# Attention denominators: GpSimd sums the whole first and almost the whole fourth query block, and the last block of all is split differently

## Chip, core and metric

The kernel runs on one core of one Trainium2 chip. The metric is device time in microseconds (us) of one execution; the runs of the kernel before gave 3556.69, 3558.69 and 3559.23 us, median 3558.69.

## The reference

One transformer block with adaptive layer norm, on x of shape (4, 2048, 512), all in float32. Shifts, scales and gates come from a conditioning vector:

```python
mod = (_silu(L0_c) @ L0_wmod).reshape(L0_c.shape[0], 6, 1, -1)
sa, ca, ga, sb, cb, gb = (mod[:, 0], mod[:, 1], ...)
h = _layernorm(x) * (1 + ca) + sa
x = x + ga * attention(h)          # 16 heads of 32, causal softmax, latent keys and values, rotary part of 32
h = _layernorm(x) * (1 + cb) + sb
x = x + gb * ffn(h)                # r = sigmoid(xr @ W_r.T), k = relu(xk @ W_k.T)**2, out = r * (k @ W_v.T)
```

xr and xk mix each token with the one before it. The part that matters here is the softmax of the attention: every query row needs the sum of its exponentials (the denominator), and the weighted values are divided by it.

## The kernel before

There are three stages one after the other: `projection` (queries, keys, values into scratch in memory), `attention`, `feedforward`. The attention works through 16 units (`NU`): a unit `u` is one batch and a group of four heads (`GH` = 4). In a unit the 2048 queries are four blocks `j` = 0 to 3 of 512 queries (`CH`), and block `j` has `STEPS[j]` = 4, 8, 12, 16 steps `i` of 128 keys: 40 steps a unit, 640 in all, written out one by one (no loop is left at run time). The last four steps of a block lie on the causal diagonal and are 512, 384, 256 and 128 queries wide. Block 0 is called the first block below and block 3 the fourth; the last block is the fourth block of unit 15.

A step goes through the engines so:

- TensorE computes the scores of four heads (`scores`, two matmuls each, lines L1222 and L1223) into one of three banks of PSUM.
- ScalarE takes the exponential (`exponentials`, L1062) into one of five buffers `probs` (`RING` = 5). Before step t+5 writes a buffer again, ScalarE waits until the weighted values of step t are done, and its sum, if GpSimd makes it.
- GpSimd clears the part above the diagonal (`clear_future`, L1142), on diagonal steps only, and adds the step's probabilities into a running sum of 128x2048 (`add`: L1158 and L1159 for the first two steps of a block together, L1162 after that).
- TensorE multiplies the probabilities with the values into `ps_o` (`weighted_values`, L1229), two steps at a time and two to three steps late (`LAG` = 2, `over_two_steps`, on odd steps).

The denominators have two ways. The table `SHARE_OF` has a letter for each step of a block: at G, GpSimd adds the step to `sum_g`; at T, TensorE multiplies its probabilities by a column of ones into `ps_d` directly (the second call of `over_keys` in `weighted_values`). At the end of the block `close_denominators` multiplies `sum_g` by ones into `ps_d` as well. It waits for GpSimd's last add of the block, and since TensorE runs its instructions in order, everything behind it waits too. `CLOSE_AT` puts it two steps after the block's last step (four in the second and third block). If a block's letters end in T and the closing isn't put later, `CLOSES_FIRST` puts it ahead of the last two weighted values, otherwise behind them. VectorE then inverts `ps_d` (L1111) and scales the output (L1115).

`pool_order` writes GpSimd's order: adds in the order of steps, and the clears at the places that `CLEAR_AHEAD` names, as pairs (step cleared, step whose add it stands before).

Between these parts of a unit, TensorE also computes the row maxima of the unit after it, in pieces of up to 512 columns (`maximum`, L1206), which VectorE reduces (L1098, L1101). `deal` spreads some 160 pieces over the steps, after a count of TensorE's work in each pair of steps (`streams`), in which a step with T counts twice. Unit 15 has no unit after it, and its last block therefore has no pieces.

When the attention is over, the last output is stored, all engines meet, and `feedforward` starts. Its first VectorE instruction zeroes a tile `h2` (L1400).

Of the kernel before, what the change touches and what calls it, by code (L numbers as in the profile page):

```python
# [23 lines left out]
NB, T, D = 4, 2048, 512  # L24
NH, HD, DR = 16, 32, 32
DC = 128
CH = 512
NCH = NB * T // CH
TCH = T // CH
# [4 lines left out]
NU = NG * NB  # L34
# [92 lines left out]
def projection(nc, keep, dram, scratch, prj, ops):  # L127

    with ExitStack() as ctx:
# [422 lines left out]
        def _(pe):  # L552
# [105 lines left out]
            for n in range(0, NCH - 1):  # L658
# [14 lines left out]


LAG = 2
SHARE_OF = ("GGTT", "GGGGGGGG", "GGGGGGGGTGGT", "GGGGGGTGGGGGTGGT")
CLEAR_AHEAD = (((0, 0), (1, 1), (2, 1), (3, 2)),
# [3 lines left out]
CLOSE_LATER = (0, 2, 2, 0)  # L681
CLOSES_FIRST = [owners[-1] == "T" and not later for owners, later in zip(SHARE_OF, CLOSE_LATER)]
OPENED_BY_SUM = ["T" not in (owners.rstrip("T") if first else owners) for owners, first in zip(SHARE_OF, CLOSES_FIRST)]

# [4 lines left out]
    return CH - max(0, s - FIRST[j] - TB * j) * P  # L689


def sums_made():

    made, read_by = [], {}
    for j, owners in enumerate(SHARE_OF):
        mine = [i for i, o in enumerate(owners) if o == "G"]
        if j == 0:
            made.append((j, "head"))
        for n, i in enumerate(mine):
            if n:  # L700
                made.append((j, i))
            read_by[j, i] = len(made) + (n == 0)
    return made, read_by
# [148 lines left out]
def attention(nc, keep, scratch, ops, dram):  # L852


    with ExitStack() as ctx:
# [27 lines left out]
        sum_added = sem("sum_added")  # L883
# [21 lines left out]
        assert NSTEP % RING == 0  # L905

        MADE, READ_BY = sums_made()

        def heads_ready(u, s, hh):

# [5 lines left out]

        def summed(u, j, i):

            return len(MADE) * (u + 1) + READ_BY[j, i]

        def denominators_ready(u, j):

# [5 lines left out]
        STEP_OF = [(u, j, i) for u in range(NU) for j in range(TCH) for i in range(STEPS[j])]  # L928
# [2 lines left out]

        def owner(t):

            _, j, i = STEP_OF[t]
            return SHARE_OF[j][i]

        def turned(u, j):

# [191 lines left out]
        def _(pool):  # L1130
# [32 lines left out]

            def body(u):
                for j in range(TCH):
                    mine = [n for n, o in enumerate(SHARE_OF[j]) if o == "G"]
                    for what, i in pool_order(j):
                        if what == "clear" and i >= TB * j:
                            wait_alone(pool, probs_ready, heads_ready(u, FIRST[j] + i, GH - 1), pool_mark)
                            clear_future(u, j, i)  # L1170
                        if what == "add" and i in mine[1:]:
                            add(u, j, i, mine)
# [5 lines left out]
        def _(pe):  # L1178
# [56 lines left out]
            def weighted_values(u, j, i):  # L1235
# [9 lines left out]
                if i == TB * j:  # L1245
                    pe.wait_ge(v_in[j], 16 * u + 16)
                last = over_keys(ps_o, lambda hh: v[:, i // TB, i % TB, hh * HD:(hh + 1) * HD], probs[s % RING],
                                 start=(i == 0), stop=(i == STEPS[j] - 1), c0=c0)
                if SHARE_OF[j][i] == "T":
                    first = not OPENED_BY_SUM[j] and i == SHARE_OF[j].index("T")  # L1250
                    if first:
                        pe.wait_ge(o_ready, TCH * u + j + 1)
                    last = over_keys(ps_d, ones, probs[s % RING], start=first, stop=(CLOSES_FIRST[j] and i == STEPS[j] - 1), c0=c0)
                last.then_inc(pv_done, 1)

            def close_denominators(u, j):
                opens = OPENED_BY_SUM[j]
                if opens:
                    pe.wait_ge(o_ready, TCH * u + j + 1)
                pe.wait_ge(sum_added, summed(u, j, SHARE_OF[j].rindex("G")))  # L1260
                last = over_keys(ps_d, ones, sums[j % 2], start=opens, stop=not CLOSES_FIRST[j])
                last.then_inc(closed, 1)

# [22 lines left out]
def feedforward(nc, keep, dram, scratch, out, ops):  # L1286


    with ExitStack() as ctx:
# [107 lines left out]
        def _(dve):  # L1397
            dve.sem_inc(x1_copied, 1)
            dve.sem_inc(y_ready, 1)
            dve.memset(h2[:], 0.0).then_inc(carry_ready, 1)  # L1400

            def output_weight_low(c):
                dve.wait_ge(wo_hi, c + 1)
# [403 lines left out]
```

## Time and profile before

| | |
|---|---|
| median of three runs | 3558.69 us |
| profiled execution, its own time | 3560.19 us |
| its span, first to last instruction | 3558.5 us |
| TensorE (PE) busy | 3488.7 us, 98% |
| GpSimd (POOL) busy | 2668.1 us, 75% |
| VectorE (DVE) busy | 2552.5 us, 72% |
| ScalarE (ACT) busy | 1801.0 us, 51% |
| mean granted TensorE clock | 0.992 of full |

The profile is of one execution. Busy is the time in which an engine has at least one instruction running; the ends of matmuls are modelled. The shares are means over three stages with different limits; the attention takes the span from about 450 to 2794 us.

### The profile page before, as it was taken

What the parts mean: (1) busy time and instruction counts of PE and PEld (TensorE: products, weight loads), DVE (VectorE), ACT (ScalarE), POOL (GpSimd) and SP (SyncE); (2) the same over time, 40 slices, a digit from 0 to 9 for tenths busy, and PEclk for the clock granted to TensorE, in tenths of its full rate; (3) what the DMA queues carried; (4) which work ended last, traced back from release to release, by engine and by line L of the source; (5) the groups of instructions that cost most, each with busy time, mean ns of one, the idle gap of its engine ahead of it and who ended that gap; (6) DMA issues with size and microseconds to landing.
All of it is one profiled execution on the core that took longest, in us unless ns stands there. A gap on an engine that the chain in (4) does not pass through costs nothing. (4 is left out here: it accounts for less than half of the span.)

```text
span 3558.5 us, 54217 instructions
## 1 busy us (share of the span) xinstructions
PE 3488.7 (98%) x19552; PEld 2413.4 (68%) x19552; DVE 2552.5 (72%) x5361; ACT 1801.0 (51%) x3423; POOL 2668.1 (75%) x1194
## 2 busy tenths in 40 slices
PE   8999989999999999999999999999999699999999
PEld 4777756666666666666666666666665488888887
DVE  6777777787877877777778777787774466666665
ACT  2333335555556565555565555655556344434343
POOL 2333259889889898898988988989889556666665
PEclk9999999999999999999999999999999799999999
DMA  5789763453543634626446355363461212111120
GB/s 206 272 280 323 267 149 87 113 140 81 119 113 84 156 82 102 148 70 137 97 103 140 84 116 126 71 158 84 104 156 37 74 60 71 62 70 71 72 71 36
DMA packets 232757, 426.59 MB, mean 120 GB/s; under 512 B 25380, under 2 KB 26916, under 8 KB 232488
## 3 DMA queue, kind: packets, MB, share of 16 engines
q1 hardware_dynamic: 232424, 423.10, 44.1%
q8 instruction: 155, 2.54, 0.3%
q14 instruction: 114, 0.93, 0.1%
q10 hardware_dynamic: 64, 0.02, 0.0%
HBM read 300.86 MB, written 121.65 MB: 119 GB/s over the span
## 5 line engine op out<-in xcount | busy, mean ns | idle before, releaser
L1062 ACT ACTIVATE att_probs<-att_ps_s 128x512 f32<-128x512 f32 (+3 forms) x2560 | 1308.9, 535 | 905.9 <-PE att_ps_s L1223 809.0
L1162 POOL TENSOR_TENSOR att_sum_g<-att_sum_g,att_probs 128x2048 f32<-128x2048 f32 (+3 forms) x400 | 1624.2, 4060 | 50.4 <-ACT att_probs L1062 7.6
L1098 DVE TENSOR_REDUCE att_piece_max<-att_ps_m 128x1 f32<-128x512 f32 x1520 | 963.9, 680 | 284.4 <-PE att_ps_m L1206 282.0
L1222 PE MATMUL att_ps_s<-att_q_a,att_k_a 128*128 128x512 f32 (+3 forms) x2560 | 950.8, 375 | 12.9 <-DMA att_k_b<-s_kr_hi 8.1
L1223 PE MATMUL att_ps_s<-att_q_b,att_k_b 65*128 65x512 f32 (+3 forms) x2560 | 932.2, 367 | 0.0
L1206 PE MATMUL att_ps_m<-att_k_a,att_q_a 128*128 128x512 f32 (+3 forms) x1808 | 652.4, 385 | 1.6 <-DVE att_piece_max L1098 0.9
L1101 DVE CUSTOM_DVE_ANT_0 att_ps_m<-att_ps_m,mask_qk 128x128 f32<-128x128 f32 x1008 | 476.4, 512 | 220.9 <-PE att_ps_m L1206 207.5
L1222 PEld LDWEIGHTS att_ps_s<-att_q_a,att_k_a 128*128 128x128 f32 x2560 | 485.4, 190 | 130.5 <-issue 37.1
L1229 PE MATMUL att_ps_o<-att_probs,att_v 128*32 128x512 f32 (+3 forms) x5120 | 546.3, 535 | 4.1 <-POOL att_probs L1142 4.1
L1223 PEld LDWEIGHTS att_ps_s<-att_q_b,att_k_b 65*128 65x128 f32 x2560 | 484.2, 189 | 66.7
L1206 PEld LDWEIGHTS att_ps_m<-att_k_a,att_q_a 128*128 128x128 f32 x1808 | 338.6, 189 | 223.0 <-DVE att_piece_max L1098 79.5
L1159 POOL TENSOR_TENSOR att_sum_g<-att_probs 128x1536 f32<-128x1536 f32 (+1 forms) x64 | 276.5, 4321 | 64.0 <-ACT att_probs L1062 64.0
L1229 PEld LDWEIGHTS att_ps_o<-att_probs,att_v 128*32 128x32 f32 x5120 | 137.3, 109 | 272.7 <-issue 188.3
L1111 DVE RECIPROCAL att_ps_d<-att_ps_d 128x128 f32<-128x128 f32 x256 | 232.1, 935 | 65.1 <-PE att_ps_d L1229 65.1
L1142 POOL TENSOR_SCALAR_AFFINE_SELECT att_probs<-att_probs 128x512 f32<-128x512 f32 x256 | 159.3, 635 | 146.9 <-ACT att_probs L1062 146.7
L1206 PE MATMUL att_ps_m<-att_k_next,att_q_a 128*128 128x128 f32 (+1 forms) x720 | 255.1, 380 | 0.0
L1206 PEld LDWEIGHTS att_ps_m<-att_k_next,att_q_a 128*128 128x128 f32 x720 | 133.0, 190 | 80.2 <-issue 40.7
L1417 DVE TENSOR_TENSOR ffn_x<-ffn_ps_ffn,ffn_gate 128x512 f32<-128x512 f32 x64 | 44.2, 691 | 173.6 <-PE ffn_ps_ffn L63 173.6
L1578 ACT ACTIVATE ffn_act_f<-ffn_relu 128x512 f32<-128x512 f32 x64 | 40.5, 632 | 248.9 <-DVE ffn_relu L1490 248.9
L1101 DVE DVE_READ_ACCUMULATOR2_ANT att_piece_max<- 128x1 f32 x1008 | 143.4, 142 | 0.0
L523 POOL TENSOR_TENSOR prj_h_lo<-prj_h_f,prj_h_hi 128x512 fp32r<-128x512 f32 x64 | 83.0, 1328 | 78.6 <-ACT prj_h_hi L460 78.6
L1553 ACT CAST att_q_a<-ffn_ps_t 128x512 fp32r<-128x512 f32 x128 | 75.3, 588 | 128.5 <-DVE ffn_ps_t L1458 127.5
(190 smaller groups left out, 4940.9 us busy)
## 6 DMA issues: line engine op xcount, KB each, us to landing
att_q_a<-s_q_hi SPq DMA_DIRECT2D x128, 256.0 KB, 6.0
att_q_a<-s_qr_hi SPq DMA_DIRECT2D x128, 256.0 KB, 6.8
prj_x_sb<-in_x_dram SPq DMA_DIRECT2D x16, 1024.0 KB, 5.9
s_q_hi<-prj_q_hi SPq DMA_DIRECT2D x16, 1024.0 KB, 4.2
s_q_lo<-prj_q_lo SPq DMA_DIRECT2D x16, 1024.0 KB, 5.4
s_k_hi<-prj_k_hi SPq DMA_DIRECT2D x16, 1024.0 KB, 4.5
s_k_lo<-prj_k_lo SPq DMA_DIRECT2D x16, 1024.0 KB, 7.0
s_v<-prj_v_sb SPq DMA_DIRECT2D x16, 1024.0 KB, 9.0
```

Of the source, the lines that this page charges most:

```text
L523: pool.tensor_tensor(h[1][:, c, :], h_f[:, c, :], as_f32(h[0][:, c, :]), ALU.subtract).then_inc(hlo_ready, 1)
L1062: act.activation(probs[t % RING][:, hh, c0:CH], ps_s[(GH * t + hh) % SBANKS][:, c0:CH], ACT.Exp, scale=SCALE).then_inc(probs_ready, 1)
L1098: dve.tensor_reduce(top, ps_m[:, bank, :], AX_X, ALU.max).then_inc(piece_taken, 1)
L1101: dve.tensor_tensor_reduce(ps_m[:, bank, 0:width], ps_m[:, bank, 0:width], keep["mask_qk"][:, CH - width:CH], 1.0, MASKED, ALU.add, ALU.ma ...
L1111: dve.reciprocal(cols, cols).then_inc(rden_ready, 1)
L1142: pool.affine_select(out=at, in_=at, compare_op=ALU.is_ge, fill=0.0, base=0, pattern=[[0, GH], [1, P]], channel_multiplier=-1).then_inc(cl ...
L1159: pool.tensor_tensor(sum_g[:, :, c0:CH], first[:, :, c0:CH], new, ALU.add).then_inc(sum_added, 1)
L1162: pool.tensor_tensor(sum_g[:, :, c0:CH], sum_g[:, :, c0:CH], new, ALU.add).then_inc(sum_added, 1)
L1206: mm(ps_m[:, bank, 0:width], q_a[j][:, hh, r * P:(r + 1) * P], keys, start=True, stop=True).then_inc(piece_ready, 1)
L1222: mm(out[:, c0:CH], k_a[:, hh, i * P:(i + 1) * P], q_a[j][:, hh, c0:CH], start=True, stop=False)
L1223: last = mm(out[:, c0:CH], k_b[:, hh, i * P:(i + 1) * P], q_b[low_queries(u, j)][0:2 * HD + 1, hh, c0:CH], start=False, stop=True)
L1229: last = mm(out[hh * HD:(hh + 1) * HD, c0:CH], stat(hh), mov[:, hh, c0:CH], start=start, stop=stop, skip_group_check=True)
```

## The change

Tables: the first block goes from GGTT to GGGG; the fourth from GGGGGGTGGGGGTGGT to GGGGGGTGGGGGGGGG, so that its seventh step alone stays with TensorE. In the first block each clear stands directly ahead of its own step's add. The last block of the last unit gets letters of its own, GGTGGTGGTGGGTTTT, with seven T. As no block's letters in `SHARE_OF` end in T without a later closing any more, `CLOSES_FIRST` is false everywhere: the closings of the first and of the fourth block stand behind the last two weighted values. `streams` counts fewer T, so `deal` also moves some maxima pieces. In the feedforward the zeroing of `h2` is cut to one column of each of four groups.

```diff
 LAG = 2
-SHARE_OF = ("GGTT", "GGGGGGGG", "GGGGGGGGTGGT", "GGGGGGTGGGGGTGGT")
-CLEAR_AHEAD = (((0, 0), (1, 1), (2, 1), (3, 2)),
+SHARE_OF = ("GGGG", "GGGGGGGG", "GGGGGGGGTGGT", "GGGGGGTGGGGGGGGG")
+CLEAR_AHEAD = (((0, 0), (1, 1), (2, 2), (3, 3)),
                ((4, 4), (5, 4), (6, 5), (7, 5)),
                ((8, 7), (9, 7), (10, 8), (11, 8)),
                ((12, 12), (13, 13), (14, 14), (15, 14)))
+SHARE_LAST = "GGTGGTGGTGGGTTTT"
 CLOSE_LATER = (0, 2, 2, 0)
...
+def owners_of(u, j):
+
+    return SHARE_LAST if (u, j) == (NU - 1, TCH - 1) else SHARE_OF[j]
...
-                if SHARE_OF[j][i] == "T":
-                    first = not OPENED_BY_SUM[j] and i == SHARE_OF[j].index("T")
+                if owners_of(u, j)[i] == "T":
+                    first = not OPENED_BY_SUM[j] and i == owners_of(u, j).index("T")
...
-                pe.wait_ge(sum_added, summed(u, j, SHARE_OF[j].rindex("G")))
+                pe.wait_ge(sum_added, summed(u, j, owners_of(u, j).rindex("G")))
                 last = over_keys(ps_d, ones, sums[j % 2], start=opens, stop=not CLOSES_FIRST[j])
...
-            dve.memset(h2[:], 0.0).then_inc(carry_ready, 1)
+            dve.memset(h2[:, :, CH:CH + 1], 0.0).then_inc(carry_ready, 1)
```

What it does to the order on the engines. GpSimd (lines are 8 higher in the changed kernel), from the end of a fourth block to the first block of the next unit; `128x2048` is a step of full width, `128x4x384`, `128x4x256` and `128x4x128` are the narrower ones. Before:

```order
L1162 TENSOR_TENSOR att_sum_g<-att_sum_g,att_probs 128x2048 x9
L1142 AFFINE_SELECT att_probs<-att_probs 128x4x128 x2
L1162 TENSOR_TENSOR att_sum_g<-att_sum_g,att_probs 128x4x384
L1142 AFFINE_SELECT att_probs<-att_probs 128x4x128 x2
L1162 TENSOR_TENSOR att_sum_g<-att_sum_g,att_probs 128x4x256
L1142 AFFINE_SELECT att_probs<-att_probs 128x4x128 x3
L1158 COPY att_sum_g<-att_probs 128x4x128
L1159 TENSOR_TENSOR att_sum_g<-att_probs 128x4x384
L1142 AFFINE_SELECT att_probs<-att_probs 128x4x128
```

The same place in the changed kernel, from the first clear of the fourth block on:

```order
L1150 AFFINE_SELECT att_probs<-att_probs 128x4x128
L1170 TENSOR_TENSOR att_sum_g<-att_sum_g,att_probs 128x2048
L1150 AFFINE_SELECT att_probs<-att_probs 128x4x128
L1170 TENSOR_TENSOR att_sum_g<-att_sum_g,att_probs 128x4x384
L1150 AFFINE_SELECT att_probs<-att_probs 128x4x128 x2
L1170 TENSOR_TENSOR att_sum_g<-att_sum_g,att_probs 128x4x256
L1170 TENSOR_TENSOR att_sum_g<-att_sum_g,att_probs 128x4x128
L1150 AFFINE_SELECT att_probs<-att_probs 128x4x128 x2
L1166 COPY att_sum_g<-att_probs 128x4x128
L1167 TENSOR_TENSOR att_sum_g<-att_probs 128x4x384
L1150 AFFINE_SELECT att_probs<-att_probs 128x4x128
L1170 TENSOR_TENSOR att_sum_g<-att_sum_g,att_probs 128x4x256
```

Two adds are new in the fourth block (2048 and 4x128) and two in the first (4x256, and a 4x128 that follows the rows shown, behind its clear).

TensorE, around the closing of a fourth block (`ps_d<-sum_g`; `32x512 x4` is four heads), before and then changed:

```order
L1229 MATMUL att_ps_d<-att_sum_g,ones 32x512 x4
L1229 MATMUL att_ps_o<-att_probs,att_v 32x256 x4
L1229 MATMUL att_ps_o<-att_probs,att_v 32x128 x4
L1229 MATMUL att_ps_d<-att_probs,ones 32x128 x4
L1206 MATMUL att_ps_m<-att_k_a,att_q_a 128x384
```

```order
L1237 MATMUL att_ps_o<-att_probs,att_v 32x256 x4
L1237 MATMUL att_ps_o<-att_probs,att_v 32x128 x4
L1237 MATMUL att_ps_d<-att_sum_g,ones 32x512 x4
L1214 MATMUL att_ps_m<-att_k_a,att_q_a 128x256
L1230 MATMUL att_ps_s<-att_q_a,att_k_a 128x256
```

The closing moves behind the two weighted values, and the T of the 128 wide step is gone. Around a first block's closing the rows change in the same way: the T of 256 and of 128 are gone. Counted over such rows of a unit, the maxima pieces between the closing of a first block and that of the fourth block of the same unit go from 65664 to 66432 columns, and those from there to the next first block's closing from 4480 to 3712.

GpSimd's adds in the last block, up to the end of the stage, before and then changed:

```order
L1159 TENSOR_TENSOR att_sum_g<-att_probs 128x2048
L1162 TENSOR_TENSOR att_sum_g<-att_sum_g,att_probs 128x2048 x9
L1142 AFFINE_SELECT att_probs<-att_probs 128x4x128 x2
L1162 TENSOR_TENSOR att_sum_g<-att_sum_g,att_probs 128x4x384
L1142 AFFINE_SELECT att_probs<-att_probs 128x4x128 x2
L1162 TENSOR_TENSOR att_sum_g<-att_sum_g,att_probs 128x4x256
```

```order
L1167 TENSOR_TENSOR att_sum_g<-att_probs 128x2048
L1170 TENSOR_TENSOR att_sum_g<-att_sum_g,att_probs 128x2048 x7
L1150 AFFINE_SELECT att_probs<-att_probs 128x4x128 x4
```

Ten adds of full width become eight, and the two narrower ones go to TensorE.

## Rows read from the trace of the kernel before

**Rows 1.** Windows (length; busy PE, PEld, DVE, ACT, POOL; granted clock; DMA): a unit, the last block.

```profile
1506.88:1650.92 144.04, 144.04 (x900) 92.92 (x896) 109.19 (x253) 84.36 (x164) 128.73 (x46) 1.00 0.48 110
...
2723.10:2787.50 64.40, 52.69 (x320) 25.95 (x318) 4.08 (x5) 30.71 (x65) 59.44 (x18) 0.89 0.04 15
```

**Rows 2.** Timeline of GpSimd, units 6 to 8: start, length, instructions, [idle before <-releaser].

```profile
1362.85 4.58 POOL L1159 TENSOR_TENSOR att_sum_g<-att_probs 128x2048 f32<-128x2048 f32 x1 [3.59 <-ACT att_probs L1062]
...
1437.28 42.51 POOL L1162 TENSOR_TENSOR att_sum_g<-att_sum_g,att_probs 128x2048 f32<-128x2048 f32 x9
...
1506.88 4.58 POOL L1159 TENSOR_TENSOR att_sum_g<-att_probs 128x2048 f32<-128x2048 f32 x1 [3.59 <-ACT att_probs L1062]
...
1624.06 1.22 POOL L1142 TENSOR_SCALAR_AFFINE_SELECT att_probs<-att_probs 128x512 f32<-128x512 f32 x2
1625.36 3.48 POOL L1162 TENSOR_TENSOR att_sum_g<-att_sum_g,att_probs 128x1536 f32<-128x1536 f32 x1
...
1650.92 4.59 POOL L1159 TENSOR_TENSOR att_sum_g<-att_probs 128x2048 f32<-128x2048 f32 x1 [3.59 <-ACT att_probs L1062]
1655.82 4.59 POOL L1162 TENSOR_TENSOR att_sum_g<-att_sum_g,att_probs 128x2048 f32<-128x2048 f32 x1 [0.31 <-ACT att_probs L1062]
```

**Rows 3.** GpSimd's groups by shape, unit 7 (count, busy, mean ns, idle before).

```profile
L1162 POOL TENSOR_TENSOR att_sum_g<-att_sum_g,att_probs 128x2048 f32<-128x2048 f32 x18 | 82.6, 4591 | 2.8 <-ACT att_probs L1062 0.8
...
L1162 POOL TENSOR_TENSOR att_sum_g<-att_sum_g,att_probs 128x1024 f32<-128x1024 f32 x3 | 7.1, 2379 | 0.3
...
L1162 POOL TENSOR_TENSOR att_sum_g<-att_sum_g,att_probs 128x512 f32<-128x512 f32 x1 | 1.3, 1284 | 0.1
```

**Rows 4.** The same view of the last block.

```profile
L1162 POOL TENSOR_TENSOR att_sum_g<-att_sum_g,att_probs 128x2048 f32<-128x2048 f32 x9 | 41.1, 4565 | 1.3
```

**Rows 5.** Timeline of TensorE from the end of unit 7 into unit 8.

```profile
1637.99 1.06 PE L1229 MATMUL att_ps_d<-att_sum_g,ones 128*32 128x512 f32 x8
1638.87 0.83 PE L1229 MATMUL att_ps_o<-att_probs,att_v 128*32 128x256 f32 x16
...
1639.86 0.45 PE L1206 MATMUL att_ps_m<-att_k_a,att_q_a 128*128 128x384 f32 x1
...
1650.37 1.06 PE L1229 MATMUL att_ps_d<-att_sum_g,ones 128*32 128x512 f32 x8
1651.25 0.61 PE L1229 MATMUL att_ps_o<-att_probs,att_v 128*32 128x256 f32 x8
...
1652.66 0.50 PE L1206 MATMUL att_ps_m<-att_k_a,att_q_a 128*128 128x512 f32 x1
1653.00 0.40 PE L1222 MATMUL att_ps_s<-att_q_a,att_k_a 128*128 128x512 f32 x1
1653.24 0.40 PE L1223 MATMUL att_ps_s<-att_q_b,att_k_b 65*128 65x512 f32 x1
```

**Rows 6.** Timeline of ScalarE in the last block.

```profile
2741.26 4.03 ACT L1062 ACTIVATE att_probs<-att_ps_s 128x512 f32<-128x512 f32 x8 [1.87 <-PE att_ps_s L1223]
2747.15 4.03 ACT L1062 ACTIVATE att_probs<-att_ps_s 128x512 f32<-128x512 f32 x8 [1.86 <-PE att_ps_s L1223]
2753.91 4.03 ACT L1062 ACTIVATE att_probs<-att_ps_s 128x512 f32<-128x512 f32 x8 [2.73 <-PE att_ps_s L1223]
...
2766.70 1.37 ACT L1062 ACTIVATE att_probs<-att_ps_s 128x256 f32<-128x256 f32 x4 [3.00 <-POOL att_sum_g L1162]
```

**Rows 7.** Timeline of TensorE at the end of the last block.

```profile
2776.52 1.93 PE L1229 MATMUL att_ps_o<-att_probs,att_v 128*32 128x512 f32 x8 [4.15 <-POOL att_probs L1142]
```

**Rows 8.** Timeline of VectorE from the attention into the feedforward.

```profile
2787.55 3.40 DVE L1111 RECIPROCAL att_ps_d<-att_ps_d 128x128 f32<-128x128 f32 x4 [48.70 <-PE att_ps_d L1229]
...
2794.84 1.77 DVE L1400 MEMSET ffn_h<- 128x2052 f32 x1 [3.17 <-PEq L855]
```

**Rows 9.** Timeline of GpSimd at the start of the feedforward.

```profile
2794.99 6.68 POOL L1610 TENSOR_TENSOR ffn_att_lo<-raw_att,ffn_att_hi 128x512 fp32r<-128x512 f32 x4 [10.93 <-ACT ffn_att_hi L1590]
```

More of the change, by code:

```diff
@@ L689, in step_width, with sums_made @@
     return CH - max(0, s - FIRST[j] - TB * j) * P
-def sums_made():
+def owners_of(u, j):
+    return SHARE_LAST if (u, j) == (NU - 1, TCH - 1) else SHARE_OF[j]
+def sums_made(u=0):
     made, read_by = [], {}
-    for j, owners in enumerate(SHARE_OF):
+    for j in range(TCH):
+        owners = owners_of(u, j)
         mine = [i for i, o in enumerate(owners) if o == "G"]
@@ L907, in attention @@
         MADE, READ_BY = sums_made()
+        READ_LAST = sums_made(NU - 1)[1]
         def heads_ready(u, s, hh):
@@ L917, in summed @@
         def summed(u, j, i):
-            return len(MADE) * (u + 1) + READ_BY[j, i]
+            return len(MADE) * (u + 1) + (READ_LAST if u == NU - 1 else READ_BY)[j, i]
         def denominators_ready(u, j):
@@ L932, in owner @@
         def owner(t):
-            _, j, i = STEP_OF[t]
-            return SHARE_OF[j][i]
+            u, j, i = STEP_OF[t]
+            return owners_of(u, j)[i]
         def turned(u, j):
@@ L1165, in body @@
                 for j in range(TCH):
-                    mine = [n for n, o in enumerate(SHARE_OF[j]) if o == "G"]
+                    mine = [n for n, o in enumerate(owners_of(u, j)) if o == "G"]
                     for what, i in pool_order(j):
```

## The prediction

> **What bounds the kernel now.** I read the windows of the attention first. In a unit TensorE is busy for the whole 144.04 us; GpSimd has 128.73 busy, VectorE 109.19, ScalarE 84.36 [rows 1]. So TensorE sets the pace of a unit. Then GpSimd's timeline, to see how close it stands behind. The period is the distance between equal instructions: the first add of the second block starts at 1506.88 and again at 1650.92, 144.04 apart, and each time it has waited 3.59 us for ScalarE [rows 2]. That is where GpSimd has caught up; I call it the anchor. From there it runs almost without a rest to the add of the fourth block's twelfth step: 1437.28 + 42.51 = 1479.79, which is 116.94 after that unit's anchor at 1362.85 [rows 2]. The only wait of note on that stretch is 0.31 at the second add. A full add takes 4.59 us [rows 3]. So all of GpSimd's slack lies at the seam: the end of the fourth block and the first block of the next unit, the two places that the change fills.
>
> The last block is another case. It has no maxima pieces, TensorE is busy for 52.69 of 64.40 us, GpSimd for 59.44 [rows 1], and ScalarE and TensorE wait for GpSimd by name: 3.00 us before an exponential [rows 6], 4.15 before the weighted values [rows 7]. There GpSimd is the bound, and VectorE's inversion, the store and the next stage follow directly [rows 8].
>
> **What is taken from TensorE.** A group over four heads of 512 columns takes 0.88 us (1637.99 to 1638.87) [rows 5]. Per unit the T steps of 512 and 128 in the fourth block and of 256 and 128 in the first go, 1024 columns. The four groups behind the first block's closing, two of values and two of T, take 1.41 (1651.25 to 1652.66) [rows 5]; by columns half of that, 0.70, is T. The 512 is 0.88 and the 128 in the group 1638.87 to 1639.86 (0.99, of 256, 128 and 128 columns [rows 5]) is about 0.3. Together 1.9 us a unit. If nothing waits, that is the gain.
>
> **What is given to GpSimd.** Adds of 2048, 512, 1024 and 512 elements: 4.59 + 1.28 + 2.38 + 1.28 = 9.5 us [rows 3], some 0.1 more each for the hand-over (18 full adds have 2.8 idle before them [rows 3]). The idle time is 144.0 - 128.7 = 15.3 [rows 1]; it fits, by 4 to 5 us. The trace thus says that five times the time may be moved onto GpSimd free of charge. The Trainium skill speaks against it: "GPSIMD Engine Reference", section 4.1 (Engine selection), has elementwise adds on a tile made by VectorE, GpSimd being about twice as slow. No run here shows an add of VectorE to compare; by that rule alone the 9.5 us would be a loss in each unit, 15 x (9.5 - 1.9) = 114 us slower if GpSimd set the pace, which is the case of the fourth rival below.
>
> **Where GpSimd's order meets TensorE.** The closing of the fourth block needs GpSimd's last add, which is now two adds further on, and TensorE stands still until it comes. I work it out from the anchor A.
>
> GpSimd: twelfth step's add done at A + 116.9, or 116.7 since the 0.31 wait at the second add goes when TensorE is ahead there. Then clear 0.61 and hand-over 0.08 (1624.06 + 1.22 = 1625.28 against 1625.36 [rows 2]), add 4.59, clear 0.6, hand-over, add of 1536 3.48, two clears 1.2, add 2.38, gap 0.14, add 1.28: 14.3 us. Last add done at A + 131.0, the closing can start at 131.05.
>
> TensorE before: from the first block's closing to the fourth's is 144.04 - (1650.37 - 1637.99 = 12.38) = 131.66, and the first block's closing starts 0.55 before the anchor (1650.37 against 1650.92) [rows 2, 5]. Now: the closing stands behind its two values (0.70), so at A + 0.15. Of the 131.66, the four groups behind the closing go (1.41), and the T of 512 (0.88); the values of 256 and 128 that now stand ahead of the fourth block's closing come in (0.66 for 384 columns); the pieces grow by 768 columns, 0.24 for 512 [rows 5], 0.36. That gives 130.39: TensorE is at the closing at A + 130.54 and waits 0.5 us.
>
> From there to the next first block's closing: 12.38, less 0.99 (values and T now ahead of or gone from it), plus 0.70, less 0.36 for pieces: 11.73. The next anchor, 0.15 earlier, is at A + 131.05 + 11.73 - 0.15 = A + 142.63. The period falls by 1.4 us. GpSimd then has the first block to do: from A + 131.0 four clears, a copy and adds of 3.5, 2.38 and 1.28, 10.3 us with hand-overs, so it is done at 141.3, 1.3 before the anchor: still no bound. The first block's closing at A' + 0.15 doesn't wait either.
>
> Fifteen periods at 1.4: 21 us. What I know least is the tail of 14.3: no row shows a clear directly ahead of a full add. Its bounds are no hand-over (13.9) and 0.3 each (15); with them the gain runs from 1.8 to 0.7 a period, 27 to 10 us. I take 14.3 since the hand-over of 0.08 is that of a clear and an add in this very block.
>
> **The last block.** ScalarE's bursts of eight exponentials start 5.89 us apart without a T between them and 6.76 with one (2741.26, 2747.15, 2753.91) [rows 6]: that is the pace of TensorE with ScalarE, 0.87 for a T. With T at the third, sixth and ninth step, and none at the seventh, the bursts start at 2742.13, 2748.89, 2754.78 and 2761.54; the next, of 512 and 384, takes some 3.7 for exponentials (by columns from 4.03) and 1.87 for the values after, so 256 and 128 follow at 2767.1. GpSimd has eight full adds instead of ten and the narrow ones, each 4.57 + 0.14 [rows 4]; the last is done near 2767.6, the four clears at 2770.3, about 1 us before each is asked for. The exponentials end at 2769.8, and TensorE has values and T of 512, 384, 256 and 128 columns and the closing left, 3072 columns, 5.2 us. The closing is done near 2774.9; VectorE's inversion, at 2787.55 before [rows 8], starts 12.6 us earlier. The block also starts 0.3 earlier, since the last unit's first block loses its T (0.7) and 0.4 goes into pieces. So 12.9. From below: should GpSimd still hold ScalarE up, 8; from above, if narrow steps go faster, 15.
>
> **The zeroing.** 1.77 us at 2794.84 [rows 8] become about nothing. But the first matmul group also needs GpSimd's four subtractions, which end at 2801.67 [rows 9], and the cast for the next weight waits for them too. I take 0.1 (bounds 0 and 1.7).
>
> **Sum.** 21 + 12.9 + 0.1 = 34. The profiled execution took 3560.2, of which 3558.5 are its span and 1.7 lie around it; 3560.2 - 34 = 3526.2. The median of the runs is 1.5 below the profiled execution, so I say 3525.
>
> **Rivals.**
> - No wait at the closing: GpSimd comes in time, the full 1.9 a unit is kept. 15 x 1.9 + 13 = 41.5, time 3517. For it: 0.5 us is all that is missing. Chance 0.15.
> - The wait eats most of the gain: each 0.1 us that the tail is longer costs 1.5 us in all. With the tail at 15.2 the period falls by 0.5, time 3539; at 15.7 by nothing, 3546. For it: the pieces that leave the seam may have stood in gaps where TensorE waited for ScalarE anyway, so 0.36 isn't all won. Chance 0.15.
> - The last block gives half only (GpSimd or VectorE's inversion of the block before holds the new first T at its third step): 3560 - 21 - 6 - 1.5 = 3532. Chance 0.1.
> - Slower: GpSimd becomes the bound of the unit. Its work between anchors is 141.3; up to 142.6 that costs nothing, and from 144.9 on (141.3 + 2.5%) the fifteen periods lose more than the last block wins. With adds 5% longer the cycle is 148.3, 15 x 4.3 - 13 = 51 slower, 3611. Longer they would be if VectorE's work beside them held them up. The rows speak against it: 4591 ns with VectorE busy 109 of 144 us [rows 1, 3], 4565 with 4 of 64 [rows 1, 4]. [...] Chance 0.07.
> - The moved pieces undo it: a closing or a turn that comes late lets TensorE wait at each seam for as long as was won, and the last block wins less; within 0.2%. Chance 0.05.
>
> **Numbers.** The forecast itself has 0.48, with a range of its own of 3519 to 3533. The range that takes in the first three rivals is 3512 to 3546. A measurement of this kernel tells some 0.2%, 7 us, from no change. Faster than 3551.6: 0.48 + 0.15 + 0.15 + 0.1 = 0.88; same 0.05; slower 0.07.
>
> **What would show it.** In the profile after, the period between equal adds should be near 142.6. TensorE's closing of the fourth block should name GpSimd as releaser, with about half a microsecond; GpSimd's wait before the second block's first add should shrink from 3.59 to about 1.3. In the last block no exponential should wait for GpSimd, and VectorE's last inversion should start some 34 us earlier than 2787.55. A period of 142.1 would speak for the first rival, above 143.5 for the second, an anchor without a wait for the fourth. The prediction is wrong altogether if full adds get longer than 4.6 us once they run without a rest.

## The result, and the profile after

The changed kernel takes 3524.37 us, median of four runs (3523.06 to 3526.95), against 3557.84 of the kernel before in the same comparison: ratio 0.9908, interval 0.9893 to 0.9923. That is 0.9% or 33 us faster, and the interval stays clear of 1. The forecast was 3525.

The head of the page of the profile after: the span and the busy time of each engine.

```profile
span 3524.8 us, 53405 instructions
PE 3450.0 (98%) x19088; PEld 2395.2 (68%) x19088; DVE 2556.9 (73%) x5361; ACT 1802.9 (51%) x3423; POOL 2799.4 (79%) x1252
```

GpSimd has 131 us more to do than before and TensorE 39 less. The windows of one unit and of the last block of the changed kernel, columns as in [rows 1]:

```profile
1497.72:1640.41 142.69, 141.78 (x868) 91.84 (x864) 109.56 (x253) 84.47 (x164) 138.18 (x50) 1.00 0.48 111
2702.90:2754.60 51.70, 51.68 (x356) 26.41 (x352) 4.08 (x5) 31.21 (x66) 45.16 (x15) 1.00 0.06 22
```

The unit is 1.35 shorter than in [rows 1], and GpSimd is busy for 138.18 of it instead of 128.73. TensorE now stands still for 0.91. TensorE is busy all through the last block's window. From the block's first score to VectorE's inversion it is 51.72 us (from 2702.93), where it was 64.77 (2722.78 to 2787.55); the window of the last block in [rows 1] begins 0.3 behind that score.

GpSimd's timeline from one anchor to the next, which answers to [rows 2]:

```profile
1354.96 4.60 POOL L1167 TENSOR_TENSOR att_sum_g<-att_probs 128x2048 f32<-128x2048 f32 x1 [1.22 <-ACT att_probs L1070]
...
1429.25 42.55 POOL L1170 TENSOR_TENSOR att_sum_g<-att_sum_g,att_probs 128x2048 f32<-128x2048 f32 x9
1471.76 0.63 POOL L1150 TENSOR_SCALAR_AFFINE_SELECT att_probs<-att_probs 128x512 f32<-128x512 f32 x1
1472.47 4.59 POOL L1170 TENSOR_TENSOR att_sum_g<-att_sum_g,att_probs 128x2048 f32<-128x2048 f32 x1
...
1482.37 3.82 POOL L1170 TENSOR_TENSOR att_sum_g<-att_sum_g,att_probs 128x1024 f32<-128x1024 f32 x2
...
1497.72 4.60 POOL L1167 TENSOR_TENSOR att_sum_g<-att_probs 128x2048 f32<-128x2048 f32 x1 [1.21 <-ACT att_probs L1070]
```

The period is 142.76 here. The twelfth add ends 116.84 after the anchor (1471.80 - 1354.96), the last add at 1486.19, which is 131.23 after it: a tail of 14.4. The wait at the anchor has gone from 3.59 to 1.21. The full adds still take 4.59.

TensorE's timeline at the closing of that unit's fourth block and of the next first block:

```profile
1484.26 0.86 PE L1237 MATMUL att_ps_o<-att_probs,att_v 128*32 128x256 f32 x16
1486.24 1.06 PE L1237 MATMUL att_ps_d<-att_sum_g,ones 128*32 128x512 f32 x8 [1.12 <-POOL att_sum_g L1170]
...
1497.17 0.86 PE L1237 MATMUL att_ps_o<-att_probs,att_v 128*32 128x256 f32 x16
1497.85 1.04 PE L1237 MATMUL att_ps_d<-att_sum_g,ones 128*32 128x512 f32 x8
```

The closing starts 0.05 behind GpSimd's last add and has waited for it. The first block's closing, 0.13 behind its anchor, has not. In the view of waits the new one stands first among TensorE's (us in total, times, longest):

```profile
PE att_ps_d L1237 <- POOL att_sum_g L1170: 16.1, 15, 1.4
```

It is there once in each of fifteen units, 1.07 us on average.

ScalarE in the last block of the changed kernel, which answers to [rows 6]:

```profile
2708.76 4.03 ACT L1070 ACTIVATE att_probs<-att_ps_s 128x512 f32<-128x512 f32 x8
...
2734.98 4.03 ACT L1070 ACTIVATE att_probs<-att_ps_s 128x512 f32<-128x512 f32 x8 [1.87 <-PE att_ps_s L1231]
2741.75 3.65 ACT L1070 ACTIVATE att_probs<-att_ps_s 128x512 f32<-128x512 f32 x8 [2.74 <-PE att_ps_s L1231]
2747.19 1.74 ACT L1070 ACTIVATE att_probs<-att_ps_s 128x256 f32<-128x256 f32 x6 [1.79 <-PE att_ps_s L1231]
```

No exponential waits for GpSimd any more; those that wait, wait for TensorE's scores. VectorE from there into the feedforward, which answers to [rows 8], and GpSimd at the same place [rows 9]:

```profile
2754.65 3.40 DVE L1119 RECIPROCAL att_ps_d<-att_ps_d 128x128 f32<-128x128 f32 x4 [35.64 <-PE att_ps_d L1237]
...
2761.51 0.06 DVE L1408 MEMSET ffn_h<- 128x4 f32 x1 [2.74 <-PEq L862]
2762.57 6.42 DVE L1412 TENSOR_TENSOR att_k_a<-raw_w_o,att_k_a 128x512 fp32r<-128x512 f32 x4 [0.99 <-ACT att_k_a L1599]
```

```profile
2762.10 6.34 POOL L1618 TENSOR_TENSOR ffn_att_lo<-raw_att,ffn_att_hi 128x512 fp32r<-128x512 f32 x4 [11.70 <-ACT ffn_att_hi L1598]
```

The last inversion starts 32.9 us earlier than at 2787.55. Where they come from can be added up from the anchors. The anchor of unit 0 stands at 486.25 (before 486.61): 0.36, which says nothing, as that place lies between 480.2 and 487.2 in the twelve kernels below, at 483.4 in the one that has the old tables ahead of the last block. From it to the anchor of unit 15 it was 2659.24 - 486.61 = 2172.63 and is 2639.61 - 486.25 = 2153.36: 19.27. From there to the last inversion it was 128.31 and is 115.04: 13.27. From the inversion to the end of the span it was 770.95 and is 770.15: 0.80. Together 33.7, the difference of the two spans.

### The profile page after: what moved, and what is told of

Read it like the earlier page. It is cut to its first block and busy times, and to the rows that moved or that the text cites. A ratio compares the mean times of both kernels' runs of the same rounds, so it can differ in the third digit from the quotient of the medians.

```text
span 3524.8 us, 53405 instructions
## 1 busy us (share of the span) xinstructions
PE 3450.0 (98%) x19088; PEld 2395.2 (68%) x19088; DVE 2556.9 (73%) x5361; ACT 1802.9 (51%) x3423; POOL 2799.4 (79%) x1252
## 5 line engine op out<-in xcount | busy, mean ns | idle before, releaser
L1170 POOL TENSOR_TENSOR att_sum_g<-att_sum_g,att_probs 128x2048 f32<-128x2048 f32 (+3 forms) x458 | 1757.5, 3837 | 53.8 <-ACT att_probs L1070 3.8
L1231 PE MATMUL att_ps_s<-att_q_b,att_k_b 65*128 65x512 f32 (+3 forms) x2560 | 931.3, 368 | 0.0
L1214 PE MATMUL att_ps_m<-att_k_a,att_q_a 128*128 128x512 f32 (+3 forms) x1808 | 644.1, 380 | 1.5 <-DVE att_piece_max L1106 1.0
L1231 PEld LDWEIGHTS att_ps_s<-att_q_b,att_k_b 65*128 65x128 f32 x2560 | 484.0, 189 | 64.9
L1109 DVE DVE_READ_ACCUMULATOR2_ANT att_piece_max<- 128x1 f32 x1008 | 143.4, 142 | 0.0
```

Of the source, the lines that this page charges most:

```text
L1109: dve.tensor_tensor_reduce(ps_m[:, bank, 0:width], ps_m[:, bank, 0:width], keep["mask_qk"][:, CH - width:CH], 1.0, MASKED, ALU.add, ALU.ma ...
L1170: pool.tensor_tensor(sum_g[:, :, c0:CH], sum_g[:, :, c0:CH], new, ALU.add).then_inc(sum_added, 1)
L1214: mm(ps_m[:, bank, 0:width], q_a[j][:, hh, r * P:(r + 1) * P], keys, start=True, stop=True).then_inc(piece_ready, 1)
L1231: last = mm(out[:, c0:CH], k_b[:, hh, i * P:(i + 1) * P], q_b[low_queries(u, j)][0:2 * HD + 1, hh, c0:CH], start=False, stop=True)
```

## The experiments

Each edit is given against the changed kernel. The period is the mean over units 1 to 14, from the anchors of units 1 and 15: before 144.04 ((2659.24 - 642.66) / 14), changed 142.78 ((2639.61 - 640.71) / 14). `deal` counts a kernel's own letters and so places the pieces anew, unless it says otherwise. All ratios are to the kernel before, with 95% intervals. With a block's letters go the place of its closing and, in the first block, the order of its clears; no run takes these apart. Each kernel has one profile; how far two profiles of the same units differ can be seen twice: 144.04 and 144.01 for the units of before, 142.78 and 142.68 for those of the changed kernel.

### The last block alone

```diff
-SHARE_OF = ("GGGG", "GGGGGGGG", "GGGGGGGGTGGT", "GGGGGGTGGGGGGGGG")
-CLEAR_AHEAD = (((0, 0), (1, 1), (2, 2), (3, 3)),
+SHARE_OF = ("GGTT", "GGGGGGGG", "GGGGGGGGTGGT", "GGGGGGTGGGGGTGGT")
+CLEAR_AHEAD = (((0, 0), (1, 1), (2, 1), (3, 2)),
```

> The tables of the kernel before for all blocks, and only the new letters of the last block (and the short zeroing). If the last block is a part of its own, worth what two adds fewer and the missing waits give there, the period stays at 144.0 us, VectorE's last inversion starts about 13 us earlier than 2787.55, and the time is 3544 (3542 to 3547). If the last block's gain hangs on the order of the closing, which stands ahead of the last values again here, it is 8 us or less: 3549 or more.

3546.96 us (3543.34 to 3548.04), ratio 0.9968 [0.9956, 0.9980]; period 144.01. From unit 15's anchor to the inversion 115.17. By the medians the last block and the zeroing are worth 10.6 us by themselves, at the lower edge of what I expected; by the trace the block alone is worth 13.1 (128.31 - 115.17). The rest is the units'. The closing stands ahead of the last values again here, so the gain doesn't hang on that.

### The last block with the old letters

```diff
-SHARE_LAST = "GGTGGTGGTGGGTTTT"
+SHARE_LAST = "GGGGGGTGGGGGTGGT"
```

> The changed kernel with the old letters in the last block. If the parts add up: periods of 142.7 and an end as before, 3524.4 + 13 = 3537 (3535 to 3540). If the seven T matter little because the closing stands last now, below 3530.

3533.89 us (3532.79 to 3537.78), ratio 0.9935 [0.9922, 0.9947], 1 us under the range that I expected; period 142.68, from the anchor to the inversion 126.57. With these letters 11.5 of the 13.3 are gone. The other 1.7 lie behind GpSimd's last add, which is done 124.7 after the anchor (before 124.8): from there to the inversion it is 1.9 instead of 3.5, since the closing stands last now. With the new letters the place of the closing is worth next to nothing (115.17 and 115.04). The timeline of ScalarE in this kernel's last block:

```profile
2746.48 1.36 ACT L1070 ACTIVATE att_probs<-att_ps_s 128x256 f32<-128x256 f32 x4 [2.99 <-POOL att_sum_g L1170]
2751.14 0.61 ACT L1070 ACTIVATE att_probs<-att_ps_s 128x128 f32<-128x128 f32 x3 [3.29 <-POOL att_sum_g L1170]
```

The waits for GpSimd of [rows 6] are back. So the mechanism of the last block is shown from both sides.

### The first block alone, the fourth block alone

```diff
-SHARE_OF = ("GGGG", "GGGGGGGG", "GGGGGGGGTGGT", "GGGGGGTGGGGGGGGG")
+SHARE_OF = ("GGGG", "GGGGGGGG", "GGGGGGGGTGGT", "GGGGGGTGGGGGTGGT")
```

> The changed kernel with the old letters of the fourth block; first block and last block as changed. GpSimd's tail behind the fourth block is the old one, so no wait at its closing; the first block gives its T of 256 and 128 columns, 0.7 us a unit: period 143.35, time 3544 - 10.5 = 3534 (3531 to 3537). If GpSimd's longer first block held anything up, the period would stay at 144.0 and the time at 3544.

3538.28 us (3534.79 to 3541.51), ratio 0.9945 [0.9932, 0.9957]; period 143.71, not 143.35.

```diff
-SHARE_OF = ("GGGG", "GGGGGGGG", "GGGGGGGGTGGT", "GGGGGGTGGGGGGGGG")
-CLEAR_AHEAD = (((0, 0), (1, 1), (2, 2), (3, 3)),
+SHARE_OF = ("GGTT", "GGGGGGGG", "GGGGGGGGTGGT", "GGGGGGTGGGGGGGGG")
+CLEAR_AHEAD = (((0, 0), (1, 1), (2, 1), (3, 2)),
```

> The changed kernel with the old letters and clears of the first block; fourth and last block as changed. GpSimd's last add comes 131.4 after the anchor, the closing waits for it; from there 11.4 to the next first closing, 0.55 ahead of the anchor: period 143.4, time 3544 - 10 = 3534 (3531 to 3538). If the wait at the closing cost nothing, the fourth block's full 1.2 us would show: period 142.85, time 3526.

3542.49 us (3540.71 to 3544.67), ratio 0.9957 [0.9944, 0.9969]; period 143.92, not 143.4. Both parts alone gave less than I expected, 0.33 and 0.12 instead of 0.7 and 0.6, and together less than the 1.26 of the whole change. Both were misses. But each also had pieces of its own, and this is what the next runs were made for.

### The new letters with the pieces of before

```diff
-        own += GH * step_width(s) * (2 if SHARE_OF[j][s - FIRST[j]] == "T" else 1)
+        own += GH * step_width(s) * (2 if ("GGTT", "GGGGGGGG", "GGGGGGGGTGGT", "GGGGGGTGGGGGTGGT")[j][s - FIRST[j]] == "T" else 1)
```

> The changed kernel with the maxima pieces dealt by the old letters, so that 768 columns of pieces stay in the seam. If the closing of the fourth block is held by GpSimd, TensorE only waits longer there (1.6 instead of 1.25) and the pieces behind the closing cost their 0.36: period 143.06, time 3530 (3527 to 3532). If the place of the pieces doesn't matter, 3524.

3532.75 us (3530.12 to 3533.68) against 3559.07, ratio 0.9922 [0.9908, 0.9936]; period 143.31. That is above the range that I expected. GpSimd's last add stays at 131.16 after the anchor, but from the closing to the next first closing it takes 12.17 us instead of 11.6. So the pieces are worth 0.5 a unit within this change, more than the 0.36 that I gave them. And TensorE's wait at the closing, where I expected 1.6, is shorter than the changed kernel's 1.07, not longer:

```profile
PE att_ps_d L1237 <- POOL att_sum_g L1170: 10.7, 14, 1.0
```

That is 0.76 on average, and 0.72 in most units. With the 768 columns taken back to the seam, TensorE reaches the closing 0.3 later than in the changed kernel. What the pieces win ahead of the closing is hidden in the changed kernel, since TensorE then waits for GpSimd anyway.

### The pieces alone

The line of the last experiment, with the changed kernel's letters in it as constants; `SHARE_OF` and `CLEAR_AHEAD` as before.

```diff
-SHARE_OF = ("GGGG", "GGGGGGGG", "GGGGGGGGTGGT", "GGGGGGTGGGGGGGGG")
-CLEAR_AHEAD = (((0, 0), (1, 1), (2, 2), (3, 3)),
+SHARE_OF = ("GGTT", "GGGGGGGG", "GGGGGGGGTGGT", "GGGGGGTGGGGGTGGT")
+CLEAR_AHEAD = (((0, 0), (1, 1), (2, 1), (3, 2)),
...
-        own += GH * step_width(s) * (2 if SHARE_OF[j][s - FIRST[j]] == "T" else 1)
+        own += GH * step_width(s) * (2 if ("GGGG", "GGGGGGGG", "GGGGGGGGTGGT", "GGGGGGTGGGGGGGGG")[j][s - FIRST[j]] == "T" else 1)
```

> The letters, the clears of the first block and the place of the closings are those of the kernel before; only the maxima pieces lie as in the changed kernel, and the last block has its new letters. If the pieces act only by shortening TensorE's way from the fourth block's closing to the next first block's, nothing is won without the letters, since the rest of the unit gets longer by as much: period 144.0, time 3546. If the new places of the pieces are worth something in themselves: period 143.5, time 3538.

3532.95 us (3530.36 to 3534.19), ratio 0.9928 [0.9914, 0.9942]; period 143.14. This is the surprise of the study. Not one letter is changed ahead of the last block, no add is moved to GpSimd, the number of columns is the same, and the period falls by 0.90: more than my higher expectation. Two anchors of GpSimd in this kernel, 143.20 apart:

```profile
1500.18 4.58 POOL L1167 TENSOR_TENSOR att_sum_g<-att_probs 128x2048 f32<-128x2048 f32 x1 [3.07 <-ACT att_probs L1070]
...
1643.38 4.60 POOL L1167 TENSOR_TENSOR att_sum_g<-att_probs 128x2048 f32<-128x2048 f32 x1 [3.09 <-ACT att_probs L1070]
```

TensorE's timeline at the two closings:

```profile
1631.00 1.07 PE L1237 MATMUL att_ps_d<-att_sum_g,ones 128*32 128x512 f32 x8
...
1642.82 1.06 PE L1237 MATMUL att_ps_d<-att_sum_g,ones 128*32 128x512 f32 x8
```

From closing to closing it is 11.82, against 12.38 in [rows 5]: 0.56 less. The rest of the unit, to which the 768 columns went, did not get longer by 0.36 but shorter by 0.34. The distance from a step's first score to that of the next (by the first matmul of line L1223, now L1231) shows where, in us in unit 7, for the steps whose number of pieces changed:

```text
step (from 0)    1     4     16    38    39    |  6     15    17    29    36
pieces before    5     6     1     4     4     |  1     2     4     0     5
pieces now       4     5     0     3     3     |  2     3     5     1     6
us before        4.35  3.04  2.11  1.96  4.97  |  1.99  5.26  4.86  3.93  2.62
us now           4.00  2.62  1.91  1.59  4.45  |  2.21  5.48  5.07  4.18  2.94
difference      -0.35 -0.42 -0.20 -0.37 -0.52  | +0.22 +0.22 +0.21 +0.25 +0.32
```

A piece that leaves a step at the seam (38 and 39 at the end of the fourth block, 1 and 4 at the start of the next unit; all but 4 are narrow) gives back 0.35 to 0.52. One that is put in elsewhere costs 0.2 to 0.3, and the one that leaves step 16 gives back 0.20. (The widths of the pieces in a step change too, so this is no price of one piece.) Steps 38 and 39 lie ahead of the fourth block's closing, which is why that part got shorter too.

### Each block's letters with the changed kernel's pieces

The first and the fourth block alone again, with the constant line of "The pieces alone".

> First block GGGG, fourth block as before, with the pieces of the changed kernel. The same letters with pieces dealt for them gave 143.75. If the letters of the first block are worth their 0.7 us and the other 0.4 were lost to the pieces: period 143.35, time 3533. If the pieces have no part in it: 143.75, 3539.

3521.90 us (3519.57 to 3522.04), ratio 0.9897 [0.9883, 0.9911]; period 142.53, below both expectations. It is 1.18 below the same letters with pieces of their own. The first block's letters are worth 0.61 over the pieces alone, near the 0.70 of the sum. The fourth block's closing starts at 1482.95 in this kernel and waits for nothing.

> Fourth block with its seventh step alone at T, first block as before, with the pieces of the changed kernel. The same letters with pieces dealt for them gave 143.97, GpSimd's twelfth add being 0.6 us later than in the changed kernel. If the pieces did that: period 143.4, time 3534, twelfth add done 116.8 after the anchor. If the letters of the fourth block are worth nothing while the first block stays: 143.9, 3541.

3531.63 us (3530.78 to 3532.64), ratio 0.9926 [0.9912, 0.9940]; period 143.24. Half a hit: the time is better than with its own pieces, but the period is 0.1 above that of the pieces alone, and the twelfth add is done 117.3 after the anchor instead of 116.8, as GpSimd has waited 0.5 for ScalarE on the way. Its view of waits says why nothing is won:

```profile
PE att_ps_d L1237 <- POOL att_sum_g L1170: 12.9, 15, 1.1
```

TensorE waits 0.86 for GpSimd in each unit. Were the period shorter by just that, it would be 142.38, 0.76 under that of the pieces alone; this is an estimate. In the changed kernel the same two letters cost 142.78 - 142.53 = 0.25 on top of the first block's. With the other profile of the same units, 142.68, it is 0.15. By times alone (0.9897 and 0.9908, intervals that overlap) the two can't be told apart. That these letters win nothing rests on the periods; how much they cost isn't settled.

### One T fewer on GpSimd: no wait

```diff
-SHARE_OF = ("GGGG", "GGGGGGGG", "GGGGGGGGTGGT", "GGGGGGTGGGGGGGGG")
+SHARE_OF = ("GGGG", "GGGGGGGG", "GGGGGGGGTGGT", "GGGGGGTGGGGGGGGT")
...
-CLOSES_FIRST = [owners[-1] == "T" and not later for owners, later in zip(SHARE_OF, CLOSE_LATER)]
+CLOSES_FIRST = [False] * TCH
```

> The changed kernel with the 16th step of the fourth block (128 columns) at T again, and the closing still behind the values. GpSimd's last add comes 1.42 earlier, at 129.7 after the anchor; TensorE has 0.25 more and is at the closing at 130.2. If GpSimd's tail sets the period, the wait goes and the period falls by 1.0 to 141.7: time 3524.4 - 15 = 3509 (3505 to 3514). If TensorE's own work sets it, one T more costs 0.25 x 15: 3528.

3508.79 us (3507.77 to 3512.51) against 3559.07, ratio 0.9859 [0.9845, 0.9872]; period 141.67. A hit in both numbers, and the fastest kernel here. Its pieces are those of the changed kernel in each step (counted in unit 7), so they have no part in it. GpSimd's last add and TensorE's closing in this kernel:

```profile
1615.57 2.39 POOL L1170 TENSOR_TENSOR att_sum_g<-att_sum_g,att_probs 128x1024 f32<-128x1024 f32 x1
```

```profile
1617.93 0.40 PE L1237 MATMUL att_ps_d<-att_probs,ones 128*32 128x128 f32 x8
1618.14 1.04 PE L1237 MATMUL att_ps_d<-att_sum_g,ones 128*32 128x512 f32 x8
```

The sum is ready at 1617.96, 0.18 ahead of the closing. TensorE has one T of 128 columns more and GpSimd one add of 1.28 less, and the wait is gone.

### The closings two steps later

```diff
-CLOSE_LATER = (0, 2, 2, 0)
+CLOSE_LATER = (2, 2, 2, 2)
...
-        CLOSE_AT = {t + CLOSE_LATER[j]: (u, j) for t, (u, j) in TAKE_AT.items()}
+        CLOSE_AT = {t + (CLOSE_LATER[j] if (u, j) != (NU - 1, TCH - 1) else 0): (u, j) for t, (u, j) in TAKE_AT.items()}
```

> The changed kernel with the closings of the first and fourth block two steps later (the very last one excepted). The wait of 1.25 at the fourth block's closing goes, no work is added: if that wait is on the path, the period falls by up to 1.2 to 141.5, time 3506 (3503 to 3512). If the inversions that VectorE then makes later hold TensorE up by as much, or GpSimd's order was the limit all along, 3520 to 3526.

3549.40 us (3545.09 to 3553.05), ratio 0.9972 [0.9962, 0.9982]; period 144.21. A clear miss: no closing waits, and yet the period is 1.4 longer. As `deal` also knows where closings stand, the pieces differed; so the same with the pieces of the changed kernel:

```diff
-    closes = lambda m: CLOSING * any((FIRST[j] + STEPS[j] + 2 + CLOSE_LATER[j]) % NSTEP == 2 * m for j in range(TCH))
+    closes = lambda m: CLOSING * any((FIRST[j] + STEPS[j] + 2 + (0, 2, 2, 0)[j]) % NSTEP == 2 * m for j in range(TCH))
```

> All closings two steps later than the last, as tried, but with the pieces of the changed kernel, which leave room for the closings at their old places. If the pieces made the trial lose: no wait at any closing, period 141.5, time 3506. If the later closings themselves cost (the fourth block's output is then scaled later and the bank is free later): period near 144, time 3546, with GpSimd waiting for ScalarE in the middle of the unit.

3543.97 us (3542.44 to 3545.21), ratio 0.9961 [0.9948, 0.9974]; period 143.91. Pieces are not what made it lose. VectorE's timeline behind the first block's closing, which now stands in the middle of the second block:

```profile
1512.31 1.39 DVE L1106 TENSOR_REDUCE att_piece_max<-att_ps_m 128x1 f32<-128x512 f32 x2 [2.45 <-PE att_ps_m L1214]
1513.62 0.96 DVE L1119 RECIPROCAL att_ps_d<-att_ps_d 128x128 f32<-128x128 f32 x1
1514.48 1.22 DVE L1106 TENSOR_REDUCE att_piece_max<-att_ps_m 128x1 f32<-128x512 f32 x2
...
1521.62 2.48 DVE L1106 TENSOR_REDUCE att_piece_max<-att_ps_m 128x1 f32<-128x512 f32 x4
```

and TensorE's at the same place, and its view of waits:

```profile
1517.16 0.50 PE L1214 MATMUL att_ps_m<-att_k_a,att_q_a 128*128 128x512 f32 x1 [0.55 <-DVE att_piece_max L1106]
...
PE att_ps_m L1214 <- DVE att_piece_max L1106: 12.6, 31, 0.6
```

VectorE has four inversions of 0.95 and the scaling between its reductions and runs from 1512.31 to 1526.5 without a rest (the last row shown ends where its window ends). TensorE's next pieces wait for it: 12.6 us in 31 places, 0.8 a unit, where the changed kernel has 1.0 in 3. Steps 8 to 11 are 2.1 us longer than in the changed kernel (by the starts of their first scores). The other 1.3 are in the spacing of matmuls, whose ends are modelled, and can't be put down to waits one by one. So VectorE's part is shown for 0.8 of the 2.1.

### The seventh step to GpSimd too

As the kernel with no wait, with the letters of the fourth block `GGGGGGGGGGGGGGGT`.

> As the run with the 16th step at T, but the seventh step goes to GpSimd: one full add more (4.74), 3.3 us more than the changed kernel in all, and 0.6 us less for TensorE. If the closing's wait sets the period, it grows by all of 3.3 to 146.0, time 3524 + 50 = 3574 (3570 to 3578). If GpSimd's own cycle (141.5 + 3.3 = 144.8) sets it, 3556. If TensorE's work sets it, 3515.

3609.92 us (3609.63 to 3614.18) against 3559.07, ratio 1.0143 [1.0130, 1.0157]; period 148.52, where I expected 146, and the time is 32 us above the top of my range. It is slower, as the prediction's fourth rival would be, but not by its mechanism: GpSimd still has 2.0 us to spare at its anchor. TensorE's timeline, and windows, at the end of a fourth block:

```profile
1656.87 1.06 PE L1237 MATMUL att_ps_o<-att_probs,att_v 128*32 128x512 f32 x8 [0.92 <-POOL att_probs L1150]
1662.05 1.51 PE L1237 MATMUL att_ps_o<-att_probs,att_v 128*32 128x384 f32 x8 [4.12 <-POOL att_probs L1150]
```

```profile
1660.00:1672.00 12.00, 9.95 (x62) 7.02 (x66) 6.16 (x14) 4.19 (x9) 10.23 (x8) 0.72 1.04 213
1672.00:1684.00 12.00, 12.00 (x91) 7.79 (x83) 9.38 (x27) 7.97 (x18) 9.76 (x8) 1.00 0.53 136
```

TensorE waits not for the sum but for the clears, which stand in GpSimd's order behind an add that has come 4.6 later. That is 5.0 us in this unit, and after it the granted clock of the stretch is 0.72 of full; in windows of 2 us it is 1.00 up to 1660 and 0.50, the lower level, from 1662 to 1666. A score of 512 columns goes from 0.40 to 0.63 us there. Neither was in my 146.

## Why the prediction was right, and which steps of it were not

The time was right, and the last block's part for the reason given. The units gave 19.3 us, where I had 21. That the sum still came out at 33.7 for 34 is in part luck: 1.2 us of it lie ahead of unit 0's anchor and behind the inversion, and the change isn't shown to have won them. Inside the units three terms were mis-sized and made up for one another, which is luck too: the moved pieces (0.90 won, where I had nothing), the fourth block's T groups (0.9 for 1.2) and the wait at its closing (1.1 for 0.5).

**The tail.** 14.3 from the twelfth add to the last: 14.4. A clear directly ahead of a full add starts the add 0.71 later (1471.76 to 1472.47), as I took it. The last add came at 131.13 to 131.24 after the anchor in eleven of the units 1 to 14, some 0.3 later in three, for 131.0. Full adds stayed at 4.59.

**TensorE's way to the closing.** I had it there at A + 130.54, with 0.5 to wait; it waits 1.07. Of the 0.6, some 0.2 is GpSimd's tail and 0.4 is that TensorE comes sooner. The step that failed is the price of the moved pieces: I charged the rest of the unit 0.36 for 768 columns, as if a column cost the same wherever it stands. The pieces alone made that part 0.34 shorter and the part from closing to closing 0.56 shorter, where I had +0.36 and -0.36, in sum nothing. The difference of 0.70 ahead of the closing is more than the 0.4, because the T groups gave less there than I took: 1.29 for 1.41 at the first block's closing, and 0.02 for 0.22 (the T of 512 against the values that come in) at the fourth's.

**So the 1.4 a unit was right for a partly wrong reason.** By the prediction 1.9 came from T and 0.5 went into the wait. The runs, added one by one, show 0.90 from pieces, 0.61 from the first block's letters and -0.25 from the fourth's: 1.26. In another order the shares differ; taken last, the pieces are worth 0.53. Without the wait the gain would be 144.04 - 141.67 = 2.4, which is what the kernel with the last step left at T reaches; of it 1.5 is from letters. The fourth block's letters, which I priced at 1.2 less 0.5, are the one part that doesn't pay. Between closings they take 0.9 from TensorE, 0.02 ahead of the fourth block's and 0.87 behind it (12.48 to 11.61), and bring a wait of 1.1. Of that, GpSimd's last add of 1.28 is nearly all: with it left to TensorE the period is 1.1 shorter.

**The seam after the closing.** 11.73 to the next first closing; 1497.85 - 1486.24 = 11.61. GpSimd's rest of 1.3 at the anchor is 1.21, and the first block's closing at 0.15 behind the anchor is at 0.13.

**The last block.** 12.9 predicted, 0.3 of it since the block starts earlier; 13.27 measured from the anchor, 0.22 of it ahead of the block's first score. GpSimd's last add is done 108.3 after the anchor (2747.95 - 2639.61; worked out 2767.6 - 2659.24 = 108.4), the bursts are some 6.77 apart with a T and 5.90 without, and both runs on it agree by their traces.

**The zeroing.** 0.1 predicted, at most 0.8 measured, the whole change behind the inversion. VectorE's next instruction is 7.92 behind the inversion instead of 8.98, but it now waits 0.99 for ScalarE, and GpSimd's subtractions start as far behind the inversion as before (7.45 and 7.44), which is what I had named. No run takes the zeroing alone. The twelve other kernels all have it and take 769.7 to 770.9 from the inversion to the end of the span, for 770.9 before, so nothing of the 0.8 is shown to be its own.

**The rivals.** "No wait" is a price, not what happened: its 3517 was too careful, the kernel without the wait runs 3509. "The wait eats most" happened to the fourth block's letters alone. Its ground, that pieces at the seam had stood in gaps and so won less, was the wrong way round: they won more. "GpSimd becomes the bound" didn't happen, though 9.5 us a unit went to it: GpSimd had 15 us idle in a unit, and the kernel is 0.9% faster. The Trainium skill's "GPSIMD Engine Reference", section 4.1 (Engine selection), has elementwise adds made by VectorE, GpSimd being about twice as slow with two inputs. No run here makes such an add on VectorE, so none shows whether that holds here. The 114 us that I worked out beside it counted all 9.5 us as lost, though they fit into idle time; the fourth rival's own price is 51. The full add of the seventh step, put on GpSimd as well, made the kernel 1.4% slower than before.

What is only partly settled is why a piece costs more at the seam. TensorE's weight loads between the two closings name VectorE's reductions, in the kernel before

```profile
1644.45 0.19 PEld L1206 LDWEIGHTS att_ps_m<-att_k_a,att_q_a 128*128 128x128 f32 x1 [0.62 <-DVE att_piece_max L1101]
1645.87 0.19 PEld L1206 LDWEIGHTS att_ps_m<-att_k_a,att_q_a 128*128 128x128 f32 x1 [0.20 <-DVE att_piece_max L1101]
1647.42 0.19 PEld L1206 LDWEIGHTS att_ps_m<-att_k_a,att_q_a 128*128 128x128 f32 x1 [0.20 <-DVE att_piece_max L1101]
```

and with the pieces alone moved

```profile
1637.36 0.19 PEld L1214 LDWEIGHTS att_ps_m<-att_k_a,att_q_a 128*128 128x128 f32 x1 [0.62 <-DVE att_piece_max L1109]
```

That is 1.02 us of such waits against 0.62, 0.40 of the 0.56 between the closings. VectorE takes 0.68 for a reduction of 512 columns, so it may fall behind in a narrow step full of pieces. But weight loads overlap matmuls ([rows 1]: loads for 92.92 us of a unit in which matmuls fill all 144.04), so the idle time of a load isn't all lost, and no run took the reductions away: VectorE as the cause is argued, not shown.

## What to carry to other kernels

When an engine's spare time is filled, look for the place where its result is wanted, not only at its sum: GpSimd had 15 us idle in a unit and the change put 9.5 there, and still the last add of 1.28 cost a microsecond in each unit, since it stood directly ahead of a closing. A table that also feeds a planner changes two things; run the planner's part alone, as it may be the larger one. And a piece of work has no one price: one that left the steps at the seam gave back up to twice what one cost that was put in elsewhere.

## What was not expected of the hardware

Windows of the kernel before at the end of its last block, beside the 1.00 of the changed kernel's whole last block above:

```profile
2745.00:2765.00 20.00, 19.99 (x121) 9.45 (x113) 0.00 (x0) 12.09 (x25) 19.43 (x5) 1.00 0.00 1
2765.00:2776.00 11.00, 3.06 (x20) 2.38 (x16) 0.00 (x0) 2.21 (x8) 10.71 (x4) 0.73 0.00 0
2776.00:2787.50 11.50, 7.75 (x56) 2.29 (x56) 0.00 (x0) 0.00 (x0) 7.98 (x6) 0.67 0.00 0
```

TensorE was busy for 3.06 of 11 us while it waited for GpSimd, and in that stretch and the next the granted clock was 0.73 and 0.67 on average. In windows of 2 us it is 1.00 (2.4 GHz) up to 2769 and 0.50 (1.2 GHz) from 2771 to 2779. So the old last block also ended at a lower clock: a group of 512 columns has 1.93 us in [rows 7] and 1.06 in [rows 5]. The 12.9 could still come out nearly right: I read the old end as it was, took the new block's times from rows at 1.00, and the new block has 1.00 throughout, with TensorE busy for 51.68 of 51.70 us. In the kernel with the seventh step on GpSimd the same fall, to 0.72, follows waits of 5 us. The short waits of 1.1 us at the changed kernel's closings are followed by no fall: the granted clock of its unit is 1.00.
